# Macaron block on one core: closing norm of attention half 0 moved into earlier chunks of the last pair, the next sequence's norm given its own semaphores, banks and engine, the last turn placed ahead of the GELU

## The diff under test

There are four parts. (1) In the last attention pair the sums of half 0 move from chunk 6 to chunk 5 (into bank 0), its output projection from 8 to 7, and its centring, variance, norm and rounding by about one chunk. (2) The norm of the next sequence gets semaphores of its own (`z...`) and keeps to banks 6 and 7; ScalarE copies the centred values to `z`, and GpSimd multiplies them by the deviation (`fresh_z`) between blocks 1 and 2 of the next layer, where VectorE did it in `finish`. (3) The rounding of half 1 (`rounded_h(2)`, `rest_h(2)`) moves from `finish` into step 0 of the following layer, and the order of `finish` changes on all engines. (4) In step 8 of every feed-forward layer ScalarE copies the turned probabilities out before the first GELU; the rounding of `z` for the next sequence moves from steps 6 and 7 to behind step 8.

```diff
@@ -39,7 +39,7 @@
 LN_EXP = "natural_log_exp_and_others"
 
 SQ_FLOOR = 2.0 ** -63
-LNS = 3 + 2 * LAYERS
+LNS = 2 + 2 * LAYERS
 RING = 4
 PIECES = [(0, P), (P, T // 2), (T // 2, T)]
 GATE = [0, 4, 0, 6, 4, 6]
@@ -134,6 +134,8 @@
         acol_in = [sem(f"acol_in{j}") for j in range(2)]
         x_out = sem("x_out")
         y_set = sem("y_set")
+        zcen_done, zsplit_done, zvar_done, zvln_done, zrstd_done, z_done = map(
+            sem, ("zcen_done", "zsplit_done", "zvar_done", "zvln_done", "zrstd_done", "z_done"))
         ones_set = sem("ones_set")
         turns = sem("turns")
         zeros_set = sem("zeros_set")
@@ -255,6 +257,7 @@
             with sp.Fori(0, SEQS) as s:
                 sp.wait_ge(x_ready, s * 2 + 2)
                 sp.wait_ge(cen_done, s * (2 * LNS) + 2)
+                sp.wait_ge(zcen_done, s * 2)
                 sp.dma_start(xn[:, :], xt[s + 1]).then_inc(x_in, 16)
                 attn_loads(s)
                 sp.wait_ge(res_done, s * 4 + 4)
@@ -310,6 +313,11 @@
                 for b in range(2):
                     pool.wait_ge(res_done, s * 4)
                     product(y[:, half(b)], z[:, half(b)], ones[:, :]).then_inc(y_set, 1)
+
+            def fresh_z(s):
+                for b in range(2):
+                    pool.wait_ge(zrstd_done, s * 2 + b + 1)
+                    product(z[:, half(b)], z[:, half(b)], rstd[:, b, :]).then_inc(z_done, 1)
 
             def fresh_x(s):
                 for b in range(2):
@@ -350,8 +358,11 @@
                 fresh_x(s)
                 layer(s * (2 * LAYERS) + 1)
                 attn(s)
-                for l in range(LAYERS):
-                    layer(s * (2 * LAYERS) + LAYERS + l)
+                layer(s * (2 * LAYERS) + LAYERS, range(2))
+                fresh_z(s)
+                layer(s * (2 * LAYERS) + LAYERS, range(2, NB))
+                layer(s * (2 * LAYERS) + LAYERS + 1)
+                pool.wait_ge(z_done, s * 2 + 2)
                 rest_h(s * (2 * LAYERS) + 2 * LAYERS)
             layer(SEQS * 2 * LAYERS, range(2))
 
@@ -372,7 +383,7 @@
             def fresh_centre(s):
                 pe.wait_ge(x_in, s * 16 + 32)
                 for b in range(2):
-                    mm(psum[:, 6 + b, :], centre[:, :], xn[:, half(b)], start=True, stop=True).then_inc(cen_done, 1)
+                    mm(psum[:, 6 + b, :], centre[:, :], xn[:, half(b)], start=True, stop=True).then_inc(zcen_done, 1)
 
             def prepared(l):
 
@@ -535,8 +546,6 @@
 
             def blocks(this, lay, below, later, entry, head=False, fresh=False):
                 (queries_keys, values, turned, scores, turned_probs, weighted, centred, variance, up, down) = this
-                if below is None and not head:
-                    fresh_deviated()
                 for c in range(NB + 1):
                     if c == 1 and below is None and not head:
                         fresh_settled()
@@ -593,7 +602,7 @@
                     down(1)
 
             def ffn(s, ph, entry=None):
-                lay, ln = s * (2 * LAYERS) + ph * LAYERS, s * LNS + (1 if ph == 0 else 4 + LAYERS)
+                lay, ln = s * (2 * LAYERS) + ph * LAYERS, s * LNS + (1 if ph == 0 else 3 + LAYERS)
                 parts = [layer(lay + l, l, ln + l) for l in range(LAYERS)] + [layer(lay + LAYERS, 0, None)]
                 for l in range(LAYERS):
                     fresh = ph == 1 and l + 1 == LAYERS
@@ -703,13 +712,11 @@
 
                 def leaving_centre(b):
                     pe.wait_ge(att_done, (s + 1) * (2 * APAIRS) + b - 1)
-                    if b == 0:
-                        pe.wait_ge(arc_done, (s + 1) * (2 * APAIRS) - 1)
-                    mm(psum[:, (1, 3)[b], :], centre[:, :], x[:, half(b)], start=True, stop=True).then_inc(cen_done, 1)
+                    mm(psum[:, (1, 4)[b], :], centre[:, :], x[:, half(b)], start=True, stop=True).then_inc(cen_done, 1)
 
                 def leaving_variance(b):
                     pe.wait_ge(lsq_done, (s * LNS + 2 + LAYERS) * 2 + b + 1)
-                    mm(psum[:, (3, 2)[b], :], meanw[:, :], lsq[:, b, :], start=True, stop=True).then_inc(var_done, 1)
+                    mm(psum[:, (3, 5)[b], :], meanw[:, :], lsq[:, b, :], start=True, stop=True).then_inc(var_done, 1)
 
                 def pair(it, q, last=False):
 
@@ -731,13 +738,15 @@
                             output(it - 1, 1, 1, (att_done, it * 2 - 1))
                         if c == 6 and not last:
                             project(g, 1 - q, 1, 1, 0, (alo_done, g * 4 + 3))
-                        if c == (6 if last else 7):
+                        if c == 5 and last:
+                            summed(it, 0, 0, (arc_done, it * 2))
+                        if c == 7 and not last:
                             summed(it, 0, 1, (att_done, it * 2))
+                        if c == 7 and last:
+                            output(it, 0, 2, (amax_done, it * NR + NR))
                         if c == 8 and last:
-                            output(it, 0, 2, (amax_done, it * NR + NR))
+                            leaving_centre(0)
                         if c == 9 and last:
-                            leaving_centre(0)
-                        if c == 10 and last:
                             leaving_variance(0)
                         if c == 8 and not last:
                             values(g, 0, 0, (alo_done, g * 4 + 4))
@@ -870,14 +879,15 @@
                     summed(it, 1, 2, (att_done, it * 2 + 1))
                     queries_keys(0)
                     output(it, 1, 3, (ln_done, (s * LNS + 2 + LAYERS) * 2 + 1))
-                    leaving_centre(1)
                     fresh_centre(s)
                     queries_keys(1)
+                    leaving_centre(1)
+                    fresh_variance(0)
                     leaving_variance(1)
-                    fresh_variance()
+                    turned(0)
+                    fresh_variance(1)
+                    queries_keys(2)
                     pe.wait_ge(ln_done, (s * LNS + 2 + LAYERS) * 2 + 2)
-                    turned(0)
-                    queries_keys(2)
 
                 return entry_norm, entry_projections, entry_rows, rest
 
@@ -893,16 +903,12 @@
             turned(0)
             queries_keys(2)
             with pe.Fori(0, SEQS) as s:
-                def fresh_variance():
-                    for b in range(2):
-                        pe.wait_ge(lsq_done, (s * LNS + 3 + LAYERS) * 2 + b + 1)
-                        mm(psum[:, 4 + b, :], meanw[:, :], zsq[:, half(b)], start=True, stop=True).then_inc(var_done, 1)
-
-                def fresh_deviated():
-                    pe.wait_ge(vln_done, (s * LNS + 3 + LAYERS) * 2 + 2)
+                def fresh_variance(b):
+                    pe.wait_ge(zsplit_done, s * 2 + b + 1)
+                    mm(psum[:, 6 + b, :], meanw[:, :], zsq[:, half(b)], start=True, stop=True).then_inc(zvar_done, 1)
 
                 def fresh_settled():
-                    pe.wait_ge(ln_done, (s * LNS + 3 + LAYERS) * 2 + 2)
+                    pe.wait_ge(zvln_done, s * 2 + 2)
 
                 at = attn(s)
                 ffn(s, 0, at)
@@ -1003,34 +1009,37 @@
 
                 return rounded_h, squares, norms, queries, values, weights, turned, centred_squares, deviations, gelu
 
-            def blocks(this, first, below, later, entry, fresh=False):
+            def blocks(this, first, below, later, entry, fresh=False, fresh_count=None):
                 (rounded_h, squares, norms, queries, values, weights, turned, centred_squares, deviations, gelu) = this
                 for c in range(NB + 1):
-                    if c == NB:
-                        gelu(0)
                     if c:
                         turned(c - 1, 0)
                         turned(c - 1, 1)
+                    if c == NB:
+                        gelu(0)
                     if c + 1 < NB and (c or first):
                         norms(c + 1)
                     if c + 2 < NB:
                         squares(c + 2)
                     if c == NB - 1:
+                        if first:
+                            act.wait_ge(z_done, fresh_count + 2)
                         deviations(0)
                     if c < NB:
                         weights(c, 0)
                         values(c, 0)
                         values(c, 1)
                         weights(c, 1)
-                    if c == 0 and below:
+                    if c == 0 and (below or first):
                         rounded_h(2)
-                    if fresh and c in (NB - 2, NB - 1):
-                        for i in ((0, 1), (2,))[c - NB + 2]:
-                            later[0](i, z)
                     if c + 1 < NB:
                         queries(c + 1)
                     if c == NB - 2:
                         centred_squares(0)
+                if fresh:
+                    act.wait_ge(z_done, fresh_count + 2)
+                    for i in range(3):
```

(75 more changed lines are left out.)

## The computation

```python
def _layernorm(x, axis=-1, eps=1e-05):
    m = jnp.mean(x, axis=axis, keepdims=True)
    v = jnp.var(x, axis=axis, keepdims=True)
    return (x - m) / jnp.sqrt(v + eps)

def _layer(x, ...):                      # one of the two layers of _L0_ffn_ref
    h = shift_token(x)
    q, k, v = jnp.split(h @ wqkv, 3, axis=-1)
    q = l2norm(q) * qs
    k = l2norm(k) * ksc
    q, k = rotary_xpos(q, k)
    x = x + local_attention(q, k, v) @ wo
    h = layernorm(shift_token(x)) * lg + lb
    a, g = jnp.split(h @ w1 + b1, 2, axis=-1)
    return x + (a * jax.nn.gelu(g, approximate=False)) @ w2 + b2

x = L0_attn_X
x = x + 0.5 * _L0_ffn_ref(_layernorm(x), ...)
x = x + _L0_attn_ref(_layernorm(x), ...)  # 16 heads of 64, causal, ALiBi
x = x + 0.5 * _L0_ffn_ref(_layernorm(x), ...)
```

## Baseline

| | |
|---|---|
| median of three runs | 3033.51 us (3032.29 to 3037.62) |
| profiled execution | 3035.25 us, span 3033.4 us |
| TensorE matmul (PE) busy | 2758.7 us, 91% |
| VectorE (DVE) busy | 2044.5 us, 67% |
| ScalarE (ACT) busy | 2013.4 us, 66% |
| GpSimd (POOL) busy | 1265.0 us, 42% |
| granted TensorE clock, mean | 0.98 |

### Profiler output for the unedited kernel

The page is one execution under the profiler, slowest core; times in us unless marked ns, Lnnn a source line. Parts: engine busy times, 40 slices in busy tenths (PEclk is TensorE's granted clock), DMA queues, the critical chain, the costliest instruction groups (busy, mean ns, idle before and its releaser), DMA issues. The chain is left out here.

```text
span 3033.4 us, 58777 instructions
## 1 busy us (share of the span) xinstructions
PE 2758.7 (91%) x19042; PEld 1661.2 (55%) x19170; DVE 2044.5 (67%) x4302; ACT 2013.4 (66%) x5058; POOL 1265.0 (42%) x1274
## 2 busy tenths in 40 slices
PE   6998999899889899988989889999899988999898
PEld 4673444466666444456766544445666654444665
DVE  6776666577676666657677666656767766664875
ACT  4775666678677566666767656657767765665775
POOL 3332545534432355553343134555335314455433
PEclk8998999999999999999999999999999999999999
DMA  2000111000000111100000011100000001110000
GB/s 89 26 2 21 38 37 35 2 2 2 9 26 1 28 33 34 35 2 1 1 9 26 1 37 37 37 19 2 1 1 28 7 3 38 37 37 18 1 1 8
DMA packets 41279, 58.31 MB, mean 19 GB/s; under 512 B 9168, under 2 KB 30288, under 8 KB 40784
## 3 DMA queue, kind: packets, MB, share of 16 engines
q1 hardware_dynamic: 41040, 55.21, 6.0%
HBM read 53.09 MB, written 2.10 MB: 18 GB/s over the span
## 5 line engine op out<-in xcount | busy, mean ns | idle before, releaser
L1100 ACT ACTIVATE aprobs<-psum,acol 128x512 f32<-128x512 f32 (+3 forms) x768 | 405.7, 578 | 390.7 <-PE psum L666 305.7
L339 POOL TENSOR_TENSOR acc<-acc,aprobs 128x512 f32<-128x512 f32 (+3 forms) x512 | 449.7, 901 | 303.1 <-ACT aprobs L1100 303.1
L277 POOL TENSOR_TENSOR rot<-rot,tsin 128x512 f32<-128x512 f32 x260 | 332.6, 1282 | 562.1 <-DVE tsin L1309 561.8
L1518 DVE CUSTOM_DVE_ANT_0 lsq<-psum,arow 128x512 f32<-128x512 f32 (+3 forms) x768 | 397.1, 554 | 238.1 <-PE psum L637 130.0
L996 ACT ACTIVATE psum<-psum,negm 128x128 f32<-128x128 f32 x1024 | 355.7, 360 | 64.4 <-DVE negm L1320 58.3
L286 POOL TENSOR_TENSOR rot<-rot,rn 128x512 f32<-128x512 f32 x260 | 268.4, 1053 | 273.4 <-ACT rn L981 273.4
L661 PE MATMUL psum<-aqq,akk 128*128 128x512 f32 (+3 forms) x768 | 323.2, 421 | 10.3 <-ACT aprobs L1100 5.5
L682 PE MATMUL psum<-aprobs,v 128*64 128x512 f32 (+3 forms) x1536 | 331.2, 511 | 0.0
L479 PE MATMUL psum<-pt,vw 64*128 64x128 f32 x2048 | 285.4, 285 | 26.5 <-ACT pt L1001 26.5
L479 PEld LDWEIGHTS psum<-pt,vw 64*128 64x128 f32 x2048 | 247.0, 189 | 70.0 <-issue 40.2
L663 PE MATMUL psum<-aqm,akl 96*128 96x512 f32 (+3 forms) x768 | 269.5, 351 | 0.0
(11 more groups left out here) (161 smaller groups left out, 6076.4 us busy)
## 6 DMA issues: line engine op xcount, KB each, us to landing
arow<-a_rows SPq DMA_DIRECT2D x64, 512.0 KB, 4.7
awq<-a_proj SPq DMA_DIRECT2D x64, 64.5 KB, 1.9
xn<-xt SPq DMA_DIRECT2D x5, 512.0 KB, 3.4
tab<-tables SPq DMA_DIRECT2D x2, 1024.0 KB, 8.7
awv<-a_val SPq DMA_DIRECT2D x32, 64.0 KB, 3.8
abv<-a_bv SPq DMA_DIRECT2D x32, 64.0 KB, 3.8
awo<-a_out SPq DMA_DIRECT2D x32, 64.0 KB, 1.8
out<-x SPq DMA_DIRECT2D x4, 512.0 KB, 3.2
```

Of the source, the lines that this page charges most:

```text
L277: nc.gpsimd.tensor_tensor(r, r, tsin[:, i, :], ALU.add).then_inc((addq_done, addk_done)[i], 1)
L339: nc.gpsimd.tensor_tensor(to, to, new, ALU.add).then_inc(acc_done[j], 1)
L1100: fn(aprobs[:, c % 3, j, 0:qn], psum[:, 4 + j, 0:qn], ACT.Exp, bias=acol[:, q, j, kb:kb + 1], scale=D ** -0.5).then_inc(ap_done[j], 1)
L1518: last = nc.vector.tensor_tensor_reduce(junk[:, j, 0:kn], psum[:, bank + j, 0:kn], arow[:, j, k:k + kn], 1.0, -3e38, ALU.add, ALU.max, acc ...
```

## Expected

TensorE was taken to bound the kernel, busy 91% of the span; savings of 18 us (end of attention), 15 (ahead of the GELU), 6 (rounding of z) and 4 (clock) sum to 43 us, giving 2990 us, range 2973 to 3010.

## Timing with the edit

The kernel now needs 1.7% less time.

| | before | after |
|---|---|---|
| median | 3035.02 us (4 runs, 3032.29 to 3037.62) | 2982.6 us (4 runs, 2982.12 to 2983.14) |
| ratio, 95% interval | | 0.9827 (0.981 to 0.9844) |
| span of the profiled execution | 3033.4 us | 2980.4 us |
| TensorE matmul busy | 2758.7 us | 2737.7 us |
| granted TensorE clock, mean | 0.98 | 0.985 |

The kernel is 52.4 us faster. Spans fell by 53.0 us: 21.0 us of it is busy time of TensorE for the same 19042 matmuls, 32.0 us is idle time.

What follows compares the result with a forecast made beforehand.

Steps and rivals of the forecast that it cites:

- four kinds of wait: TensorE's waits at attention's end, ahead of the GELU, for qt in steps 6 and 7, and one lowering the clock: 43 us.
- End of attention: Once per sequence, earlier norm, multiplies on GpSimd and later rounding of half 1 cut TensorE's waits: 18 us in all.
- The wait of 1.95 us for the rounding of half 0: At the end of attention, TensorE's wait before the output projection; the earlier norm was to remove it.
- The net of 4.5 us per sequence: Estimated saving at the end of attention, with two more ScalarE copies considered; 18 us in all.
- about 1 us for the rounding of half 1: At the end of attention, moving this rounding into step 0 was to give about 1 us back.
- The multiplies for z ahead of the maxima: In step 0, VectorE's two multiplies (1.29 us) precede the maxima during TensorE's 2.49 us wait; GpSimd was to take them.
- The turn ahead of the GELU: In 16 layers, earlier copies of turned probabilities leave about 0.7 us of wait each, from 26.5 us total: 15 us saved.
- The rounding of z away from steps 6 and 7: Of the waits for qt, up to 1.5 us each, one per sequence goes: 6 us saved.
- The clock, forecast 4 us: After the 2.5 us wait the granted clock falls to 0.61; a shorter wait may keep it: 4 us.
- The strongest counter-case, 3042 us: Added copies and GpSimd multiplies delay first blocks 5 us per sequence, eating the gains: 3042 us; slower had chance 0.05.
- Its other half: In the case for 3042 us, the lower clock only moves to another wait, so gains ahead of the GELU are eaten.

Runs made afterwards that it cites:

- the turn alone: Kernel before with only ScalarE's order in step 8 changed, copies of the turned probabilities ahead of the first GELU: 3012.85 us, ratio 0.9938.

## Review

### Why the prediction was right, and where its terms were off

The prediction was a kernel faster by 43 us, for four kinds of wait; the change made it faster by 52.4 us (3035.02 to 2982.6). **The main cause is that two places where TensorE stood idle were cleared: the end of attention, and step 8 of each feed-forward layer. TensorE's idle time fell by 32.0 us. Its busy time for the same matmuls fell by 21.0 us, as it also lost 16.9 us less to the lower clock (61.4 to 44.5 us); behind step 8 of the last layers that loss went from 15.4 us to none, and there the idle stretch is shown to be its cause.** The other 4 us of busy time are not accounted for. With step 8 alone changed the kernel took 3010.11 us, 27.5 us above the changed kernel; that much hangs on the other parts of the change, which clear the end of attention. The forecast of the whole was nearer than its terms, which is in part luck: two terms were too small (end of attention, clock), one (the rounding of `z`) gained nothing, and one loss was not in it.

1. *End of attention, forecast 18 us.* The direction was right and the size too small. From the last sums to the first scores of the next stage the time fell from between 19.3 and 21.0 us to 13.6 us, 24.6 us over the four sequences, and the wait in the first step behind it gave another 2.0. The wait of 1.95 us for the rounding of half 0 behaved as forecast: with the work of half 0 put back by one chunk it was 1.94 us again and the kernel took 2992.49 us, 9.9 us more. The net of 4.5 us per sequence was an estimate and no sum: the savings it named are 1.95, 1.29 and, read as a gain, about 1 us for the rounding of half 1, 4.2 together. What it left out are the short waits in `finish` (before: 1.2 us for `x`, 0.8 for the output, 0.8 for the rotary product, 0.5 for `y`, 0.3 for the keys), of which one of 0.6 us is left. The own semaphores of the next sequence's norm and the new order of `finish` took them away together; which of the two did is open.

2. *The multiplies for z ahead of the maxima.* In the first step TensorE waits for ScalarE's copies of the values, and the two multiplies (1.29 us) were to stand in the way. They did stand there, behind VectorE's rounding of half 1, and ScalarE sat idle for the maxima:

```profile
2825.59 0.69 DVE L1296 TENSOR_TENSOR hl<-y,hh 64x512 fp32r<-64x512 f32 x1
...
2827.51 1.28 DVE L1320 TENSOR_REDUCE negm<-psum 128x4 f32<-128x512 f32 x2
2828.23 0.34 ACT L996 ACTIVATE psum<-psum,negm 128x128 f32<-128x128 f32 x1 [1.78 <-DVE negm L1320]
```

With both gone the wait fell by 0.5 us only, from 2.49 to 1.98, because ScalarE's own queue is what ends last now. It computes squares for a later block from 2781.73 to about 2782.8, while the first maxima, begun at 2781.29, are ready before that:

```profile
2781.29 1.29 DVE L1326 TENSOR_REDUCE negm<-psum 128x4 f32<-128x512 f32 x2 [1.96 <-PE psum L457]
...
2781.73 1.08 ACT L981 ACTIVATE sq<-psum 128x512 f32<-128x512 f32 x2
...
2782.70 0.35 ACT L1002 ACTIVATE psum<-psum,negm 128x128 f32<-128x128 f32 x1
```

With the two multiplies alone back on VectorE the wait stayed at 1.99 us (2985.29 us in all, against 2982.6). So giving them to GpSimd bought nothing once the rounding was out of the way.

3. *The turn ahead of the GELU, forecast 15 us.* The wait went from 26.5 to 12.6 us, 13.9 us, and what remains is 0.8 us in each of 16 layers where 0.7 was forecast. With the GELU ahead again the kernel took 2993.5 us, 10.9 us more. The later GELU cost nothing: its table load (1.28 us) and itself (0.69 us) ran beside the weighted sums. The Trainium skill, page "ScalarE: Activation LUTs", section "What ACT_TABLE_LOAD costs", puts the load itself at about 1283 ns; this trace agrees, with 1.28 us. In the order before, this load and the GELU stood in front of the copies of the turned probabilities, which TensorE waited for and which run without a load of their own.

4. *The rounding of z away from steps 6 and 7, forecast 6 us.* The waits for `qt` fell from 24.8 to 20.6 us, 4.2 us, from 1.5 to at most 1.1 us each. But the step that the term rests on, that time won there is won for the kernel, does not hold. Two kernels that differ in the place of this rounding alone (both with the copies ahead of the GELU) show it: the waits for `qt` were 24.5 and 18.5 us, 6.0 us less as forecast, and the waits at the loop's edge 10.1 and 16.0 us, so that TensorE's idle time was 260.0 and 261.0 us.

5. *The clock, forecast 4 us.* This term was the most mis-sized. Before, the stretch behind the turn ran at a mean granted clock of 0.57 for 12 us in the last sequence, and the last layers took 98.0 us in the first sequence and 102.9 in the other three: 4.9 us more, three times, 14.7 us. After, they took 95.2 us in all four, with no time lost to the clock. That the wait was the cause is shown: with spare matmuls in the 2.5 us wait of the old kernel and nothing else moved, the last layers took 97.9 us each. But such a gain is not kept in full. That kernel became only 8.8 us faster, and with the turn alone (3012.85 us) 10.2 of the 15.4 us came back, half of it in the stage with attention and half in layer 0 of the first stage. Over the whole run the time lost to the clock is 61.4 us before, 57.0 with the turn alone, 54.8 with the wait filled, and 44.5 after. The changed kernel lost 5.1 us more than before in layer 0 of the first stage, and the clock still fell in two sequences behind the 1.98 us wait of the first step. The Trainium skill, page "TensorE: Matmul & The Clock Gate", Part 1, describes the gate as one that follows how busy the array has been recently. The traces agree, since the same stretch came down to 1.2 GHz in three sequences of four behind a wait of 2.5 us and in none with that wait filled.

6. *Not forecast: a loss at the edge of the loop.* Layer 0 behind the edge took 105.1 to 105.5 us after, against 102.9 to 105.8, 3.9 us more in sum. TensorE's waits there that no instruction of another engine ends came to 11.7 us before and 16.0 us after. With the later rounding of `z` as the only difference they went from 10.1 to 16.0 us. It is not the whole of it: with the later rounding and the GELU ahead of the copies they were 12.3 us. Why the place of a rounding on ScalarE moves them stays open.

7. *The strongest counter-case, 3042 us,* had the added copies and GpSimd's multiplies delay the first blocks by 5 us per sequence. That did not happen: ScalarE's two copies ran at 2771.91 and 2772.86 in the stretch where TensorE projected block 1, and GpSimd's multiplies (2.51 us) fell into its slack: TensorE's waits for GpSimd's rotated values are 4.3 us after, against 4.9. Its other half, that the lower clock only moves to another place, came true for 5.1 of the 15.4 us.

The parts together, by stages: 28.4 us from attention and the layer behind it, 26.0 from the last layers, 2.6 from layer 1 of the first stage, less 3.9 from layer 0, is 53.1 us against 53.0 of the spans.

### What to carry to other kernels

Where an engine must both change its table and hand something to the engine that bounds the kernel, let it hand over first; here the wait behind a load of 1.28 us and a GELU of 0.69 us was 1.4 us, and 0.8 with the copies ahead. Add up all the short waits of a stage that is bound by order, not only the long ones. Count a wait as won only when the bounding engine's idle time over the whole run has fallen: the rounding of `z` took 6 us from one wait and gave them to another. Where the clock falls behind a wait, expect part of the gain to be lost again at another place.

### What was not expected of the hardware

Kernels that differ by one wait of about 2 us lost time to the clock at different places. Behind step 8 of the last layers it was 15.4 us before, in three of four sequences, and nothing with the turn alone or the wait filled; in layer 0 of the first stage it was 15.4 before, 20.5 with the turn alone and 11.9 with the wait filled; in layer 1 of that stage 0, 0 and 6.8 us. A wait's length alone does not tell: the wait of 1.4 us in layer 1 of the first stage was followed by no fall in four sequences of the kernel before, and by one in two of four with the longer wait filled elsewhere. The wait of 2.5 us was followed by a fall in three of four, that of 0.8 us in its place by none. Ten spare matmuls of TensorE in each sequence made a kernel 8.8 us faster.

A VectorE instruction that the order of ScalarE in step 8 does not touch, the last rounding of half 1, took 0.69 us in all sequences before and 1.58 us in all four with the turn alone, and TensorE's wait behind it was 2.49 and 3.37 us.
